# Query bias of a cross-attention moved from TensorE to Pool, its set-up moved one layer up, and the next layer's head moved three slots sooner

## The edit

The matmuls that add bq are gone, and the matrix of ones with them; Pool adds bq to the query rows in SBUF, ahead of splitting them. ScalarE does the four scalings and Pool the clearing of the value tiles, and both stand at the head of the expert layer, before its loop (one `yield` more in each generator, one `advance` more in `in_turn`). x3's first batch uses bank MISC in place of MISC + 1, x3 enters three slots sooner (F2_ALONE 27 to 24), and the two waits on f2 are placed anew.

```diff
@@ -134,6 +134,7 @@
 def staged_pipeline(eng, prep, main):
 
     all_stages(prep(0, 0))
+    yield
     with eng.Fori(0, B // 2 - 1) as i:
         all_stages(main(2 * i, 0, prep(2 * i + 1, 1)))
         all_stages(main(2 * i + 1, 1, prep(2 * i + 2, 0)))
@@ -604,11 +605,21 @@
         steps = Steps(K, "pool_step")
         pool_clear_expanded(K, pool, h, steps)
         if wo is not None:
+            for i in range(h["ve"].shape[1]):
+                nc.gpsimd.memset(h["ve"][:, i, :, DH + 1:E], 0.0)
+                last = nc.gpsimd.memset(h["ve"][:, i, :, DH:DH + 1], 1.0)
+            last.then_inc(cleared.sem, 1)
+            yield
             pool.wait_ge(scaled.sem, scaled.after(0))
         for b, n in slots(3):
             if n == 2 and alive(b + 2):
                 pool_split_k(K, pool, s, h, b + 2)
             if n == 5 and alive(b + 2):
+                if bias is not None:
+                    q = h["qs"][:, b % 2].rearrange("p (t d) -> p t d", t=T)
+                    pool.wait_ge(s["qs"].sem, s["qs"].after(b + 2))
+                    nc.gpsimd.tensor_tensor(q, q, bias["q"][:].unsqueeze(1).broadcast_to([P, T, D]), ALU.add).then_inc(steps.sem, 1)
+                    pool.wait_ge(steps.sem, steps.next())
                 pool_split_q(K, pool, s, h, b + 2)
             if n == 6 and alive(b + 3):
                 pool_rows(K, pool, steps, s, b + 3, mask)
@@ -631,16 +642,13 @@
             nc.vector.tensor_copy(K.mask_q[:], K.mask_u8[:])
             nc.vector.tensor_copy(K.identb[:], K.ident[:])
         if rows_done is not None:
+            yield
             dve.wait_ge(rows_done.sem, rows_done.after(0))
         dve_row_stats(K, dve, steps, s, 0)
-        dve.wait_ge(inputs[1], inputs[0])
-        nc.vector.tensor_scalar(wq[:], wq[:], scale, None, ALU.mult).then_inc(scaled.sem, 1)
-        if bias is not None:
-            nc.vector.tensor_scalar(bias["q"][:], bias["q"][:], scale, None, ALU.mult).then_inc(scaled.sem, 1)
-            nc.vector.tensor_scalar(wo[:], wo[:], tg, None, ALU.mult).then_inc(scaled.sem, 1)
-            nc.vector.tensor_scalar(bias["o"][:], bias["o"][:], tg, None, ALU.mult).then_inc(scaled.sem, 1)
-            dve.wait_ge(scaled.sem, scaled.after(0))
-        dve_clear_values(K, dve, h, cleared)
+        if bias is None:
+            dve.wait_ge(inputs[1], inputs[0])
+            nc.vector.tensor_scalar(wq[:], wq[:], scale, None, ALU.mult).then_inc(scaled.sem, 1)
+            dve_clear_values(K, dve, h, cleared)
         if load_all is not None:
             nc.vector.memset(K.ctxT[C:C + 1, :], 1.0)
         for b, n in slots(3):
@@ -674,6 +682,13 @@
         if load_all is not None:
             act.wait_ge(inputs[1], inputs[0])
             nc.scalar.activation(K.gates[:], K.g_all[:], ACT.Tanh)
+        if bias is not None:
+            act.wait_ge(inputs[1], inputs[0])
+            nc.scalar.activation(wq[:], wq[:], ACT.Identity, scale=scale).then_inc(scaled.sem, 1)
+            nc.scalar.activation(bias["q"][:], bias["q"][:], ACT.Identity, scale=scale).then_inc(scaled.sem, 1)
+            nc.scalar.activation(wo[:], wo[:], ACT.Identity, scale=tg).then_inc(scaled.sem, 1)
+            nc.scalar.activation(bias["o"][:], bias["o"][:], ACT.Identity, scale=tg).then_inc(scaled.sem, 1)
+            yield
         for b, n in slots(3):
             if alive(b):
                 act_head_probs(K, act, s, h, b, n)
@@ -709,6 +724,8 @@
 
     def tensor(pe):
         inputs, more = loaded(name), loaded("more") if load_all is not None else None
+        if rows_done is not None:
+            yield
         pe.wait_ge(inputs[1], inputs[0])
         pe.wait_ge(scaled.sem, scaled.after(0))
         for b, n in slots(3):
@@ -740,10 +757,8 @@
             if n == 4 and alive(c):
                 pe.wait_ge(s["xnT"].sem, s["xnT"].after(c))
                 for t in range(T):
-                    q = K.PS[:, MISC + 1, S + t * D:S + (t + 1) * D]
-                    mm = nc.tensor.matmul(q, K.norm["xnT"][:, c % 2, t * P:(t + 1) * P], wq[:], start=True, stop=bias is None)
-                    if bias is not None:
-                        mm = nc.tensor.matmul(q, K.first_row[:], bias["q"][:], start=False, stop=True)
+                    mm = nc.tensor.matmul(K.PS[:, MISC + 1, S + t * D:S + (t + 1) * D], K.norm["xnT"][:, c % 2, t * P:(t + 1) * P], wq[:],
+                                          start=True, stop=True)
                 mm.then_inc(s["q_ps"].sem, 1)
             if n == 6 and alive(c):
                 pe_turn_k(K, pe, s, h, c)
...
@@ -2504,13 +2519,17 @@
 VALUES3 = 5
 
 
+def side(b):
+    return MISC if b == 0 else MISC + 1
+
+
 def quarters(lead, tail):
 
     for i in range(-lead * U3, (B + tail) * U3):
         yield i // U3, i % U3
 
 
-def perceiver_attention_programs(K, ctx, W, loaded, rows_done, prep_read):
+def perceiver_attention_programs(K, ctx, W, loaded, rows_done, prep_read, gates_read):
 
 
     nc = K.nc
@@ -2714,8 +2733,8 @@
             if n == 0 and alive(b + 2):
                 u = b % 2
                 act.wait_ge(s["cT_ps"].sem, s["cT_ps"].after(b + 2))
-                nc.scalar.activation(cnT[:, u], K.PS[0:C, MISC + 1, 0:S], ACT.Identity, scale=W["x3_lx_g"][:, 0:1], bias=W["x3_lx_b"][:, 0:1]).then_inc(s["cT"].sem, 1)
-                nc.scalar.activation(zT[:, u], K.PS[:, MISC + 1, S:2 * S], ACT.Identity, scale=W["x3_ll_g"][:, 0:1], bias=W["x3_ll_b"][:, 0:1]).then_inc(s["zT"].sem, 1)
+                nc.scalar.activation(cnT[:, u], K.PS[0:C, side(b + 2), 0:S], ACT.Identity, scale=W["x3_lx_g"][:, 0:1], bias=W["x3_lx_b"][:, 0:1]).then_inc(s["cT"].sem, 1)
+                nc.scalar.activation(zT[:, u], K.PS[:, side(b + 2), S:2 * S], ACT.Identity, scale=W["x3_ll_g"][:, 0:1], bias=W["x3_ll_b"][:, 0:1]).then_inc(s["zT"].sem, 1)
             if n == 1 and alive(b + 2):
                 u, v = b % 2, (b + 2) % VALUES3
                 if b + 2 >= VALUES3:
...
@@ -2792,7 +2811,8 @@
                                               start=(kt, j, t) == (0, 0, 0), stop=kt == KT3 - 1, skip_group_check=True)
             mm.then_inc(s["mix"].sem, 1)
 
-        low, high = [], []
+        reads = {MISC: [], MISC + 1: []}
+        low = reads[MISC]
 
         def free(bank, *reads):
 
@@ -2807,17 +2827,20 @@
                 for t in range(T):
                     mm = nc.tensor.transpose(K.PS[:, MISC, 0:P].bitcast(BF16)[:, t * P:(t + 1) * P], mtok[:, t], K.identb[:])
                 mm.then_inc(s["mT_ps"].sem, 1)
-            if (b, n) == (-2, 0):
+            if (b, n) == (-1, 0):
                 pe.wait_ge(prep_read.sem, prep_read.after(B - 1))
+            if (b, n) == (-1, 3):
+                pe.wait_ge(gates_read.sem, gates_read.after(B - 1))
             if n == 0 and alive(b + 2):
                 u = b % 2
-                free(high, (s["zT"], b + 2, 1))
+                bank = side(b + 2)
+                free(reads[bank], (s["zT"], b + 2, 1))
                 pe.wait_ge(s["c_rows"].sem, s["c_rows"].after(b + 2))
                 pe.wait_ge(s["z"].sem, s["z"].after(b + 2))
                 for t in range(T):
-                    nc.tensor.transpose(K.PS[0:C, MISC + 1, t * P:(t + 1) * P], cn[:, u, t], K.ident[:])
+                    nc.tensor.transpose(K.PS[0:C, bank, t * P:(t + 1) * P], cn[:, u, t], K.ident[:])
                 for t in range(T):
-                    mm = nc.tensor.transpose(K.PS[:, MISC + 1, S + t * P:S + (t + 1) * P], z[:, u, t], K.ident[:])
+                    mm = nc.tensor.transpose(K.PS[:, bank, S + t * P:S + (t + 1) * P], z[:, u, t], K.ident[:])
                 mm.then_inc(s["cT_ps"].sem, 1)
             if n == 1 and alive(b + 2):
                 u = b % 2
@@ -2828,18 +2851,20 @@
                 mm.then_inc(s["kc_ps"].sem, 1)
             if n in (1, 3) and alive(b + 2):
                 u, t = b % 2, n // 2
-                free((high, low)[t], (s["lat_raw"], b + 2, t + 1))
+                bank = MISC if t else side(b + 2)
+                free(reads[bank], (s["lat_raw"], b + 2, t + 1))
                 pe.wait_ge(s["zT"].sem, s["zT"].after(b + 2))
-                nc.tensor.matmul(K.PS[:, MISC + 1 - t, 0:3 * D], zT[:, u, t * P:(t + 1) * P], W["x3_wql"][:], start=True, stop=True).then_inc(s["lat_ps"].sem, 1)
+                nc.tensor.matmul(K.PS[:, bank, 0:3 * D], zT[:, u, t * P:(t + 1) * P], W["x3_wql"][:], start=True, stop=True).then_inc(s["lat_ps"].sem, 1)
             if n == 2 and alive(b + 1):
                 pe.wait_ge(s["q_rows"].sem, s["q_rows"].after(b + 1))
                 free(low, (s["kT"], b + 1, 1))
                 for kt in range(KT3):
                     mm = nc.tensor.transpose(K.PS[:, MISC, kt * P:(kt + 1) * P], unit[:, kt], K.ident[:])
                 mm.then_inc(s["kT_ps"].sem, 1)
-                free(high, (s["qT"], b + 1, 1))
+                bank = side(b + 1)
+                free(reads[bank], (s["qT"], b + 1, 1))
                 for t in range(T):
```

(18 more changed lines are left out.)

## The program it belongs to

```python
def _L2_xattn_ref(x, y, Wq, bq, Wkv, bkv, Wo, bo):        # 16 heads of 8
    q = (jnp.einsum('bld,ed->ble', x, Wq) + bq).reshape(b, l, h, dh)
    kv = (jnp.einsum('bmc,ec->bme', y, Wkv) + bkv).reshape(b, m, h, 2 * dh)
    k, v = (kv[..., :dh], kv[..., dh:])
    att = jax.nn.softmax(jnp.einsum('blhd,bmhd->blmh', q, k) * scale, axis=2)
    out = jnp.einsum('blmh,bmhd->blhd', att, v).reshape(b, l, d)
    return jnp.einsum('bld,ed->ble', out, Wo) + bo

def _L3_xattn_ref(x, latents, ...):                        # x: the context, 2 heads of 64
    xn, ln = layernorm(x, ln_x_g, ln_x_b), layernorm(latents, ln_l_g, ln_l_b)
    q = ln @ Wq.T
    kv = jnp.concatenate([xn @ Wkv.T, ln @ Wlkv.T], axis=1)
    ...
    qn, kn = rmsnorm(q, qn_g) * SCALE, rmsnorm(k, kn_g)
    ...                                                    # masked softmax(qn kn^T) v
    return out @ Wo.T + bo

x = x + jnp.tanh(g_xattn[2]) * _L2_xattn_ref(_layernorm(x), ctx, ...)
x = x + jnp.tanh(g_ffn[2]) * _L2_ffn_ref(_layernorm(x), ...)
x = x + jnp.tanh(g_xattn[3]) * _L3_xattn_ref(ctx, _layernorm(x), mask, ...)
```

## The kernel as it stood

| | |
|---|---|
| median of 3 runs | 1441.17 us (1438.08 to 1458.11) |
| the profiled execution's own time | 1448.49 us, span 1446.7 us, mean granted clock of TensorE 0.905 |
| TensorE busy | 1250.3 us (86% of the span), 9515 matmul records |
| VectorE, ScalarE, Pool busy | 831.6, 640.6, 605.7 us |
| experts m1 | about 694 to 832 us |
| x2, woven with m1 at its head and f2 at its tail | about 814 to 1000 us |
| f2 | about 1000 to 1127 us |
| x3 and the last layer | from about 1113 us on |

### Profiler output for the unedited kernel

How to read it: one execution, slowest core, us unless ns; L and a number is a source line. 1 busy time by engine, 2 the same in 40 slices (tenths; PEclk the granted TensorE clock), 3 DMA queues, 4 the chain that set the end, 5 groups by cost and what they waited for, 6 DMA issues and landing times.

```text
span 1446.7 us, 26209 instructions
## 1 busy us (share of the span) xinstructions
PE 1250.3 (86%) x9515; PEld 865.5 (60%) x9515; DVE 831.6 (57%) x2611; ACT 640.6 (44%) x1306; POOL 605.7 (42%) x1148
## 2 busy tenths in 40 slices
PE   6998555799999658888899889989999799989897
PEld 3444222477778534444688744545877477878786
DVE  5787495555443247884566668863565443455554
ACT  1677453455544225665222227774222554333322
POOL 4343473756562376873333434332322783000000
PEclk9999855899999757998899959997999999999999
DMA  4300000000000000000000000002100000000001
GB/s 131 138 1 2 0 1 0 1 1 1 1 2 1 0 1 1 2 2 1 1 0 0 1 1 2 2 2 69 61 1 1 1 1 1 1 1 0 0 0 30
DMA packets 15335, 16.83 MB, mean 12 GB/s; under 512 B 6403, under 2 KB 12565, under 8 KB 14583
## 3 DMA queue, kind: packets, MB, share of 16 engines
q1 hardware_dynamic: 15222, 15.34, 3.3%
HBM read 14.28 MB, written 1.05 MB: 11 GB/s over the span
## 4 chain that ended last, share of the span: by engine, by line
PE 40%; DVE 7%; issue 2%; POOL 1%; ACT 1%; DVEq 0%; POOLq 0%; ACTq 0%
PE banks L3031 6%; PE banks L2431 4%; PE banks L3039 4%; PE banks L2179 3%; PE banks L2169 3%; PE banks L510 2%; PE banks L2457 2%; PE banks L549 2%; PE banks L2791 2%; DVE x_minus_max L524 1%; PE banks L2762 1%; PE banks L2776 1%; DVE x_resident L2122 1%; DVE f_hiddenT L2972 1%; PE banks L2440 1%
## 5 line engine op out<-in xcount | busy, mean ns | idle before, releaser
L524 DVE TENSOR_REDUCE x_minus_max<-banks 128x2 f32<-128x512 f32 x256 | 169.8, 687 | 55.0 <-PE banks L510 54.0
L532 ACT ACTIVATE x_probs<-banks 128x512 f32<-128x512 f32 x256 | 152.0, 602 | 86.1 <-PE banks L516 84.6
L3031 PE MATMUL banks<-xnT,w_f_w 128*128 128x256 f32 x512 | 121.2, 383 | 0.0
L510 PE MATMUL banks<-x_kT,x_qT 32*128 32x256 bf16 x512 | 103.1, 303 | 20.9 <-DVE x_minus_max L524 10.9
L516 PE MATMUL banks<-x_qT,x_kT 32*128 32x256 bf16 x512 | 98.5, 289 | 2.4 <-ACT x_probs L532 1.7
L3031 PEld LDWEIGHTS banks<-xnT,w_f_w 128*128 128x128 f32 x512 | 93.7, 192 | 10.6
L3006 ACT ACTIVATE f_gate<-banks 128x512 f32<-128x512 f32 x64 | 38.3, 599 | 129.4 <-PE banks L3031 129.4
L1784 DVE CUSTOM_DVE_ANT_0 f_masked_scores<-banks,hide_later_keys 128x128 f32<-128x128 f32 (+1 forms) x256 | 77.6, 352 | 28.3 <-PE banks L1886 27.5
L2972 DVE TENSOR_TENSOR f_hiddenT<-banks,f_gate 128x512 f32<-128x512 f32 x64 | 44.0, 689 | 72.5 <-ACT f_gate L3006 72.1
L1824 ACT ACTIVATE f_probs<-banks 128x384 f32<-128x384 f32 x128 | 61.7, 499 | 51.7 <-PE banks L1892 51.3
L3039 PE MATMUL banks<-w_f_w,f_hiddenT 128*128 128x128 f32 x512 | 69.8, 279 | 15.3 <-DVE f_hiddenT L2972 15.3
(11 more groups left out here) (514 smaller groups left out, 3116.4 us busy)
## 6 DMA issues: line engine op xcount, KB each, us to landing
w_f_w<-in_f_w SPq DMA_DIRECT2D x5, 1024.0 KB, 6.8
out<-x_resident SPq DMA_DIRECT2D x1, 1024.0 KB, 5.1
x_resident<-in_x SPq DMA_DIRECT2D x1, 896.0 KB, 6.0
context_rows<-in_ctx SPq DMA_DIRECT2D x1, 768.0 KB, 4.7
contextT<-in_ctxT SPq DMA_DIRECT2D x1, 672.0 KB, 8.1
w_f_wg<-in_f_wg SPq DMA_DIRECT2D x1, 544.0 KB, 4.8
w_f_wu<-in_f_wu SPq DMA_DIRECT2D x1, 544.0 KB, 5.7
w_f_wd<-in_f_wd SPq DMA_DIRECT2D x1, 512.0 KB, 5.7
```

The source lines that it names most:

```text
L510: mm = nc.tensor.matmul(K.PS[:, SMAX0 + m % 2, t * S:(t + 1) * S], h["qT"][r, c % 3, g, t * P:(t + 1) * P], h["kT"][r, c % 3, g, :], start ...
L524: K.nc.vector.tensor_reduce(h["nm"][:, b % 2, :, n], K.PS[:, SMAX0 + n % 2, :].rearrange("p (t n) -> p t n", t=T), AX_X, ALU.max, negate=T ...
L532: K.nc.scalar.activation(h["p"][:, n % (2 * HG)], K.PS[:, ST0 + n % 2, :], ACT.Exp).then_inc(s["p"].sem, 1)
L3031: mm = nc.tensor.matmul(K.PS[:, 2 * (e % 2) + k, c * S:(c + 1) * S], W[name][:, e * HE3 + c * P:e * HE3 + (c + 1) * P], K.norm["xnT"][:, u ...
```

## A guess before measuring

TensorE was taken to bound the kernel in all three places changed. Gains of 5.8 + 3.8 + 7.5 less costs of 1.0 and 0.5 made 15.6 us, so 1425.5 us, between 1413 and 1436.

## Measured

Run time went down by 0.61%.

The kernel took 1437.9 us in the median of 20 runs (1428.53 to 1454.17), against 1441.61 us for the kernel before in 20 runs beside them (1438.08 to 1458.11). The ratio is 0.9939 with a 95% interval of 0.9918 to 0.9959, so the change gives back 8.8 us (0.0061 x 1441.61), between 5.9 and 11.8. It isn't the quotient of the medians: these lie only 3.7 us apart, and the means of the runs that the ratio uses 7.7 us (1443.30 and 1435.57), so the sign of the gain is surer than its size.

A forecast was written before the change was run, and what follows sets the result against it.

The forecast's parts named there:

- The set-up off TensorE's path: Start of the second cross-attention: scalings done earlier save 4.5 us of TensorE idle time and 1.6 of slow matmuls, less 0.3: 5.8.
- The clears at the head of the experts: Head of the expert layer: Pool's clears may hold up the second batch there, a cost of 0.5 us.
- The bias matmuls: Second cross-attention: removing the 32 bias matmuls from TensorE saves 3.8 us, about 3.5 of it at full clock.
- Pool's add: Cross-attention's query path: about 0.7 us longer on Pool, costing 1 us in the fill, with slack expected in the steady part.
- The feared case: Cross-attention: longer query path makes TensorE wait every batch, low clock stretches the fill; all gains eaten, ending at 1447 us.
- The hand-over to the Perceiver: Before the Perceiver's first batches: starting three slots sooner gives back 7.5 us, not all of TensorE's 4.9 and 4.5 us idle.
- Moves this chain about 9 us: Perceiver's first batch: the matmul and Pool's norms that hang on it come about 9 us sooner, from three slots of some 3 us.

## Review

### Why the gain was 8.8 us and not 15.6

The change was to take the set-up of the second cross-attention off TensorE's path, to add its query bias on Pool and not by TensorE, and to start the head of the Perceiver attention three slots sooner, in another PSUM bank. The forecast was 1425.5 us, between 1413 and 1436. The ratio makes it 1432.8 us (0.9939 x 1441.61), while the median itself, 1437.9 us, lies above that range. The main cause of the gain is that two hand-overs between layers got shorter: the one from the experts to the cross-attention by 5.9 us, the one to the Perceiver by 3.6 us. The main cause of its size is that Pool's new work and the shared bank cost TensorE 8 to 10 us, where the forecast had 1.5.

- **The set-up off TensorE's path (forecast 5.8 us): right, 5.9.** The wait of 4.52 us for VectorE's scalings and the half clock behind it are gone; with the set-up alone put back both returned, and the stretch from the experts' last batch to the first maximum went from 30.72 to 36.66 us.
- **The clears at the head of the experts (forecast 0.5 us): mis-sized, 2.7 to 4.4 us in the five traces with the clears in that place.** The step that failed is "may hold up the second batch there, 0.5 us". 3.4 us of clears (717.19 to 720.58 us), of the value tiles and of the tiles of the split queries and keys, stand between the first batch's biases and the second batch's row scales in Pool's order. Before, Pool did the row scales at 706.53 us, right behind the biases. Now VectorE waits for them and TensorE for VectorE, 2.3 us at the end, and in two of the five traces TensorE's clock then falls. With the clears moved ahead of the first batch's biases, where Pool waits for VectorE, the stretch fell from 29.83 to 25.67 us, the length of the kernel before. By the Trainium skill's "PSUM — Partial Sum Buffer", section "Engine vs sequencer instructions", the queues of ScalarE, VectorE and GpSimd are strict FIFO. The trace agrees: the row scales' input was ready at 715.95 us (VectorE's 0.17 us from 715.78), and they started at 720.58, behind the last clear.
- **The bias matmuls (forecast 3.8 us): mis-sized, 2.6 us.** The 0.22 us from one of them (two records) to the next matmul had been multiplied by sixteen, with some more for low clock. Removing the 32 records took 2.6 us off the cross-attention in kernels that differ in nothing else (162.67 against 160.06 us).
- **Pool's add (forecast 1.0 us in the fill, nothing in the steady part): the mechanism was misplaced.** The fill lost nothing (33.61 us from the first to the 33rd maximum with the add, 33.70 without). The steady part had no slack: "in the steady part I expect slack" failed. Four batches took 65.60 us with the add (65.25 to 65.38 in four other traces) and 63.69 without it, 0.4 to 0.5 us a batch, of the 0.72 us that the add takes. Over the whole cross-attention it is 2.0 to 2.3 us, so the whole move of the bias is worth 0.3 to 0.6 us. The feared case, a wait for the query path in every batch, did come, but at 0.5 us a batch and at full clock, so it ate the gain of this move and not all gains.
- **The hand-over to the Perceiver (forecast 7.5 us): 3.6 us in the traces, of which 1.3 to 1.5 us is idle time closed.** With the clears this is the largest miss. "Moves this chain about 9 us" nearly held for the matmul (7.7 us), but the later steps of the chain keep their places between the feed-forward's operations: the norms came 5.4 us sooner, the turned keys 2.9. And the prediction gave the bank no price. With the slots back and the bank kept, the stretch took 125.97 us against 119.08, and TensorE's idle time was 16.54 against 11.71 us; with the bank back too it was 13.03 us. So the slots save 4.8 us of idle time and the bank, which keeps them clear of the feed-forward's last read, costs 3.3 to 3.5 where it was measured, with the slots back. The other 2.1 us between before and after is busy time for the same 633 records, so clock. All five traces with the early slots have 107.0 to 107.4 us there, but of the three with the old slots one has 107.73 and two 109.4 to 109.5, so that the change brings the 2.1 us about is likely and not shown.

Added up from traces: 5.9 + 0.3 + 3.6 - 4.2 is 5.6 us, and 7.1 us where the clears cost 2.7. From the experts' first squares to the Perceiver's first addition the traces have 490.63 us before and 483.67 after, 7.0 us, within the measured 5.9 to 11.8. In the other kernels with the same code in a stretch, the stretch from the experts' last batch to the first maximum took 30.7 us, the four batches 65.3 or 65.4 and the hand-over 118.7 to 118.9, so the trace after is no exception in these places. Of the 1.4 us between 5.6 and 7.0, 1.3 lie between the cross-attention's last maximum and the feed-forward's fourth batch, whose code is the same in all eight kernels measured: 95.63 us before and 94.35 after, but 95.6 again in four kernels with the change's other parts, so this can't be put down to the change; the granted clock was 0.93 where it took 94.4 us and 0.91 where it took 95.6. Set against the forecast: the gains by themselves are 15.5 us (5.9 + 2.6 + 3.6 + 3.4) where 17.1 had been forecast (5.8 + 3.8 + 7.5), and the costs 8.4 to 9.9 us (2.7 to 4.2 for the clears, 2.3 for the add, 3.4 for the bank) where 1.5 had been. In both the bank stands with the price that it has at the old slots, which wasn't measured at the new ones. So the gains were for the most part there, and what the forecast missed was what the moved work stands in front of, and the price of the bank.

What stays open: how much the whole kernel gains from the clears moved. In the traces it is 2.7 to 4.4 us at the head of the experts, but the ratio of the kernel with them moved to the kernel before was 0.9946 (0.9909 to 0.9982), no better than the 0.9939 of the change; intervals of 0.35% to either side don't resolve 3 us. Open too is what the bank costs at the early slots beyond the 1.7 us of waits for ScalarE's reads that the trace after shows.

### What to carry to other kernels

Price a moved operation by what stands behind it in the order of its new engine, not by that engine's share of busy time: 3.4 us of clears on a Pool that was busy 42% of the span cost TensorE up to 4.4 us in one place and nothing a few operations sooner, in a gap. A chain that is started sooner gains only what the places of its later steps allow, so look at each step's place in the woven order and move them too. Where an earlier start needs a buffer that another stage shares, take the waits for that buffer off the gain before adding it up.

### What the runs showed of the hardware

- **Identical code reached the experts up to 18 us apart.** The first squares of the experts began at 694.47 us before and at 705.16 after, and between 686.87 and 701.07 us in the six other kernels, whose code up to there is the same but for two short clears at the very start. That is more than any effect of this study.
- **The clock fell behind the same wait in some executions and not in others.** Behind the wait at the experts' head, 2.30 us long, TensorE ran at half clock in the kernel after (16 matmuls in 3.27 us, granted clock of the stretch 0.78), and behind one of 2.50 us at full clock with the bias back on TensorE, where this code is the same (1.95 us, 0.84; the stretch 28.30 us against 29.83). Of the five traces with this wait, three stayed at full clock; with the slots back the 16 took 2.88 us behind 3.36 us, so the length of the wait alone doesn't decide it (2.96 us was followed by full clock). The Trainium skill's "TensorE: Matmul & The Clock Gate", section "Part 1: The HAM clock gate (the "warmup" mystery)", says of a kernel's start that the number of matmuls at the lower level is variable from run to run of one kernel. Here it is in the middle of one, and the traces agree that it varies: none of the 16 in one execution, all of them in another.
- **The first batches of the second cross-attention ran for much of their time at half clock in both kernels**: from its first to its 33rd maximum the granted clock was 0.56 before and 0.54 after, though TensorE was busy for 29.65 of 34.65 us and 28.66 of 33.61 us.
